# One gathered tile in 56 fetched row by row by SyncE, a pair of chunks ahead

## The diff under test

The last tile of every chunk with b = 1 (tile 27 of 28), in 54 of the 56 pairs, is no longer gathered by GpSimd. SyncE reads its 128 senders into `sender_list` a pair earlier, ScalarE multiplies them by 512 into `offset_list`, and SyncE loads these byte offsets into registers, 16 at a time, and issues one transfer of 512 B for each edge into `stage`, in four parts (rows 0 to 31, 32 to 47, 48 to 79, 80 to 127) at four places of its turn. In the next pair ScalarE copies `stage` into the tile's place in `rows[1][1]`, and VectorE waits for that copy beside the gathers. The two base loads of a chunk become one, and the first receivers of all chunks are read once into `window_node` in SBUF, in place of reads from HBM for every window.

```diff
 NODE_GROUPS = NODE_TILES // NG
 SHORT = NODE_TILES - NODE_GROUPS * NG
 RING = 4
+SP_ROWS = 128
+ROW_BYTES = 4 * FEAT
+SHARING = CHUNKS // 2 - 2
 
 
 LAG = 18
...
         left_col = [sb(f"left_col{b}", [P, V], I32) for b in range(2)]
         window_off = [sb(f"window_off{b}", [P, 1]) for b in range(2)]
         idx = [sb(f"idx{b}", [P, V], I32) for b in range(2)]
+        sender_list = sb("sender_list", [1, P], I32)
+        offset_list = sb("offset_list", [1, P], I32)
+        window_node = sb("window_node", [1, CHUNKS], I32)
+        stage = sb("stage", [P, FEAT])
         one_hot = [sb(f"one_hot{b}", [P, V, WINDOW]) for b in range(2)]
         square = sb("square", [P, 3, V])
         norm2 = sb("norm2", [P, V])
...
         tail_loaded = sem("tail_loaded")
         tail_saved = sem("tail_saved")
 
-        LOADS_PER = 6
+        LOADS_PER = 5
 
         def each_chunk(eng, body):
 
...
 
         def loaded_count(k, at):
 
-            return 16 * LOADS_PER * (k + 1) + (16 if at == CHUNKS - 1 else 0)
+            return 16 * LOADS_PER * (k + 1) + (32 if at == CHUNKS - 1 else 0)
 
         def last_tiles(at, h):
 
...
 
         block = ctx.enter_context(nc.Block())
 
+        table_bytes = table.rearrange("n f -> (n f)").bitcast(U8)
+
+        def in_stage(at):
+
+            return at is None or 1 <= at // 2 <= SHARING
+
+        def stages_next(at):
+
+            return at is None or at // 2 + 1 <= SHARING
+
+        def by_pool(k, b, h):
+
+            return 16 * (HALF_V - 1) * k + 16 if b == 1 and h == 1 else 16 * HALF_V * k
+
+        def fetch_rows(eng, engine, signal, first, end):
+
+            for j in range(first, end, 16):
+                _, offsets = nc.values_load_multi_w_load_instructions(
+                    offset_list[0:1, j:j + 16], engines=[engine], min_val=0, max_val=(NODES - 1) * ROW_BYTES,
+                    skip_runtime_bounds_check_because="an edge's sender is a node")
+                for i, offset in enumerate(offsets):
+                    eng.dma_start(stage[j + i:j + i + 1, :].bitcast(U8),
+                                  table_bytes[bass.ds(offset, ROW_BYTES)].rearrange("(a f) -> a f", a=1))\
+                       .then_inc(signal, 16)
+
         @block.sync
         def _(sp):
+            def fetch(first, end):
+                fetch_rows(sp, mybir.EngineType.SP, sp_gathered, first, end)
+
+            def load_senders(k):
+
+                sp.dma_start(sender_list[0:1, :], src2[bass.ds((2 * k + 1) * V + V - 1, 1), :])\
+                  .then_inc(senders_loaded, 16)
+
             def load_rows(k, b, at):
                 c = 2 * k + b
                 n = T + LAST_B if at == CHUNKS - 1 else V
...
                 sp.dma_start(attr_row[b][0:n, :, :].rearrange("t p c -> t (p c)"),
                              attr2[bass.ds(first, n), :]).then_inc(done, 16)
                 with nc.allow_non_contiguous_dma(reason="one receiver to every partition"):
-                    for s in range(2):
-                        sub0 = dst_flat[:, bass.ds(c * CHUNK + s * SUB, 1)]
-                        sp.dma_start(base[b][:, s:s + 1], sub0.broadcast_to([P, 1])).then_inc(done, 16)
+                    if at != CHUNKS - 1:
+                        firsts = dst_flat[:, bass.ds(c * CHUNK, CHUNK)].rearrange("a (s n) -> a s n", n=SUB)[:, :, 0]
+                        sp.dma_start(base[b][:, :], firsts.broadcast_to([P, 2])).then_inc(done, 16)
+                    else:
+                        for s in range(2):
+                            sub0 = dst_flat[:, c * CHUNK + s * SUB:c * CHUNK + s * SUB + 1]
+                            sp.dma_start(base[b][:, s:s + 1], sub0.broadcast_to([P, 1])).then_inc(done, 16)
                 if at != CHUNKS - 1:
                     r = r_flat[bass.ds(c * CHUNK, CHUNK)].rearrange("(g j) -> g j", g=16)
                     sp.dma_start(r_in[b][0:16, :], r).then_inc(done, 16)
...
                          x.rearrange("n f -> (n f)").rearrange("(a b) -> a b", a=P)).then_inc(sums_started, 16)
             sp.dma_start(node_sum[NODES:NODES + P, :], zeros[:, :]).then_inc(sums_started, 16)
 
-            def window_at(c):
-                first_node = sp.value_load(dst_flat[0:1, bass.ds(c * CHUNK, 1)], min_val=0, max_val=NODES - 1)
-                return node_sum[bass.ds(first_node, P), :]
-
-            def save_window(c):
-                window = window_at(c)
+            with nc.allow_non_contiguous_dma(reason="the first receiver of each chunk"):
+                first_of = dst_flat[0:1, 0:(CHUNKS - 1) * CHUNK].rearrange("a (c n) -> a c n", n=CHUNK)[:, :, 0]
+                sp.dma_start(window_node[0:1, 0:CHUNKS - 1], first_of).then_inc(nodes_loaded, 16)
+                sp.dma_start(window_node[0:1, CHUNKS - 1:CHUNKS],
+                             dst_flat[0:1, (CHUNKS - 1) * CHUNK:(CHUNKS - 1) * CHUNK + 1]).then_inc(nodes_loaded, 16)
+            for ring in range(RING):
+                sp.wait_ge(proj_saved[ring], 16 * (NODE_GROUPS // RING) + (32 if ring == 0 else 0))
+            sp.wait_ge(nodes_loaded, 32)
+            sp.sem_inc(turn_open, 1)
+
+            def windows(c, n):
+
+                _, nodes = nc.values_load_multi_w_load_instructions(
+                    window_node[0:1, bass.ds(c, n)], engines=[mybir.EngineType.SP], min_val=0, max_val=NODES - 1)
+                return [node_sum[bass.ds(node, P), :] for node in nodes]
+
+            def save_window(c, window):
                 sp.wait_ge(window_added, c + 1)
                 sp.dma_start(window, new_sum[:, :]).then_inc(window_saved, 16)
 
...
                     sp.dma_start(ln_in[b][:, :], node_sum[bass.ds((c - LAG) * P, P), :]).then_inc(ln_loaded[b], 16)
                 if has_next(at, 2):
                     load_rows(k + 1, b, None if at is None else at + 2)
+                if b == 0 and stages_next(at):
+                    load_senders(k + 1)
                 sp.wait_ge(left_ready, c + 1)
                 n = T + LAST_B if at == CHUNKS - 1 else V
                 sp.dma_start(leftover[:, bass.ds(c * V, n)], left_col[b][:, 0:n]).then_inc(left_saved[b], 16)
+                if b == 1 and stages_next(at):
+                    fetch(48, 80)
                 if norms:
                     sp.wait_ge(turn_ln[4], c - LAG + 1)
                     sp.dma_start(out[bass.ds((c - LAG) * P, P), :], ln_out[b][:, :]).then_inc(ln_saved[b], 16)
+                if stages_next(at):
+                    if b == 0:
+                        sp.wait_ge(offsets_ready, k + 1)
+                        sp.sem_inc(turn_open, 1)
+                        fetch(0, 32)
+                    else:
+                        fetch(80, SP_ROWS)
                 if from_chunk(at, 1):
-                    save_window(c - 1)
-                window = window_at(c)
-                if from_chunk(at, 1):
+                    before, window = windows(c - 1, 2)
+                    save_window(c - 1, before)
+                    if b == 0 and stages_next(at):
+                        fetch(32, 48)
                     sp.wait_ge(window_saved, 16 * c)
                 else:
+                    window, = windows(0, 1)
                     sp.wait_ge(sums_started, 32)
+                    if stages_next(at):
+                        fetch(32, 48)
                 sp.dma_start(old_sum[:, :], window).then_inc(window_read, 16)
 
             each_chunk(sp, chunk)
-            save_window(CHUNKS - 1)
+            save_window(CHUNKS - 1, *windows(CHUNKS - 1, 1))
 
 
             sp.wait_ge(window_saved, 16 * CHUNKS)
...
 
                         pool.sem_inc(rows_free, 1)
                     for v in last_tiles(at, h):
+                        if b == 1 and in_stage(at) and v == V - 1:
+                            continue
                         at_end = at == CHUNKS - 1 and h == 1 and v - HALF_V >= END_PARTS[1][0]
                         pool.indirect_dma_start(rows[b][h][:, v - h * HALF_V, :], None, table[:, :],
                                                 bass.IndirectOffsetOnAxis(ap=idx[b][:, v:v + 1], axis=0))\
...
                     cast_rows(*after(k, b, 2), None if at is None else at + 2)
                 if has_next(at):
                     silus(c + 1, nxt[1], 1)
+                if b == 0 and in_stage(at):
+                    act.wait_ge(sp_gathered, 16 * SP_ROWS * k)
+                    act.wait_ge(msg_ready, 4 * k)
+                    nc.scalar.activation(rows[1][1][:, HALF_V - 1, :], stage[:, :], ACT.Copy).then_inc(staged, 1)
+                if b == 0 and stages_next(at):
+                    act.wait_ge(senders_loaded, 16 * (k + 1))
+                    nc.scalar.activation(offset_list[0:1, :], sender_list[0:1, :], ACT.Copy, scale=float(ROW_BYTES))\
+                      .then_inc(offsets_ready, 1)
 
             def deviation(signals, n):
 
...
             act.wait_ge(const_step, CONST_STEPS)
             silus(0, 0, 0)
             silus(0, 0, 1)
+            for ring in range(RING):
```

(18 more changed lines are left out.)

## The computation

```python
xs = s @ W_up0 / sqrt(32)                 # s, v: scalar and vector features of the nodes
xv = einsum('nmc,mk->nkc', v, W_up1) / sqrt(32)
emb = radial_embedding(edge_weight)       # 8 gaussians of the edge's length
w = (silu(silu(emb @ w0 + b0) @ w1 + b1) @ w2 + b2).reshape(-1, 4, 32)
ss, vv = xs[senders], xv[senders]         # the gather
m0 = w[:, 0] * ss
m1 = w[:, 1][:, :, None] * ss[:, :, None] * Y1[:, None, :]   # Y1 = sqrt(3) * unit edge vector
m2 = w[:, 2][:, :, None] * vv
m3 = w[:, 3] * (einsum('emc,ec->em', vv, Y1) / sqrt(3))
msg_s = segment_sum(concat([m0, m3]), receivers)
msg_v = segment_sum(concat([m1, m2]), receivers)
out = concat([msg_s @ W_out0, msg_v @ W_out1]) / 8 / 16      # per node
result = layernorm(x + out)
```

## Where the time went without the edit

| | before |
|---|---|
| median of 3 runs | 3986.66 us |
| profiled execution, its own time | 3986.56 us |
| its span | 3984.8 us |
| PE busy | 3115.0 us (78%) |
| DVE busy | 2668.8 us (67%) |
| ACT busy | 1534.4 us (39%) |
| POOL busy | 2953.5 us (74%), x3141 |
| HBM read and written | 241.29 MB and 28.21 MB |
| mean granted clock of TensorE | 0.886 |

### One profiled run, no edit

How to read it: one execution, slowest core, us unless ns; L and a number is a source line. 1 busy time by engine, 2 the same in 40 slices (tenths; PEclk the granted TensorE clock), 3 DMA queues, 4 the chain that set the end, 5 groups by cost and what they waited for, 6 DMA issues and landing times. The chain is left out here.

```text
span 3984.8 us, 57568 instructions
## 1 busy us (share of the span) xinstructions
PE 3115.0 (78%) x15285; PEld 2152.8 (54%) x15508; DVE 2668.8 (67%) x6621; ACT 1534.4 (39%) x2441; POOL 2953.5 (74%) x3141
## 2 busy tenths in 40 slices
PE   6777877777778778787877777777777788787776
PEld 5555555555555555555555555555555555555554
DVE  5666666667666666766666676666676667666666
ACT  3333323443434344343334433434443433443432
POOL 3777777777777777777777777777777777777775
PEclk8988888898889888888889888988888988888988
DMA  7222222222222222222222222222222222222221
GB/s 224 57 60 60 60 59 58 64 64 63 63 63 63 62 64 63 63 64 63 62 63 63 64 63 64 62 62 63 64 64 63 63 63 62 64 63 63 64 64 52
DMA packets 253887, 263.71 MB, mean 66 GB/s; under 512 B 113469, under 2 KB 203730, under 8 KB 253730
## 3 DMA queue, kind: packets, MB, share of 16 engines
q0 software_dynamic: 100000, 205.00, 19.0%
q1 hardware_dynamic: 140944, 51.98, 5.1%
q10 hardware_dynamic: 12914, 6.40, 0.5%
HBM read 241.29 MB, written 28.21 MB: 68 GB/s over the span
## 5 line engine op out<-in xcount | busy, mean ns | idle before, releaser
L545 POOL DMA_INDIRECT rows<-projected,idx x3125 | 2948.9, 944 | 986.1 <-issue 952.2
L671 PE MATMUL w_ps<-w_diag,h 128*128 128x256 f32 x3136 | 952.9, 429 | 451.2 <-DVE msg L1131 443.4
L865 ACT ACTIVATE h<-hid_ps,bias 128x448 f32<-128x448 f32 x896 | 567.4, 633 | 896.0 <-PE hid_ps L652 445.4
L648 PE MATMUL hid_ps<-emb,w_groups 128*128 128x224 f32 x1792 | 557.1, 485 | 314.1 <-DVE emb L1050 296.9
L692 PE MATMUL win_ps<-msg,one_hot 128*64 128x256 f32 x6250 | 799.9, 388 | 0.0
L1110 DVE TENSOR_TENSOR dot<-rows,own_ps 128x1344 f32<-128x1344 f32 (+1 forms) x225 | 346.8, 1541 | 601.0 <-DMA rows<-projected,idx 600.4
L671 PEld LDWEIGHTS w_ps<-w_diag,h 128*128 128x128 f32 x3136 | 666.5, 219 | 149.6 <-issue 36.7
L648 PEld LDWEIGHTS hid_ps<-emb,w_groups 128*128 128x128 f32 x1792 | 469.5, 271 | 413.1 <-issue 348.8
L692 PEld LDWEIGHTS win_ps<-msg,one_hot 128*64 128x64 f32 x6250 | 400.4, 136 | 472.6 <-issue 326.3
L1041 DVE TENSOR_TENSOR one_hot<-iota_base,row_ps 128x1792 f32<-128x1792 f32 x112 | 226.4, 2021 | 392.3 <-PE win_ps L692 382.4
L1122 DVE TENSOR_TENSOR msg<-w_ps,rows 128x256 f32<-128x256 f32 (+1 forms) x896 | 345.2, 385 | 176.1 <-PE w_ps L671 176.1
(11 more groups left out here) (126 smaller groups left out, 2462.7 us busy)
## 6 DMA issues: line engine op xcount, KB each, us to landing
rows<-projected,idx POOLq DMA_INDIRECT x3125, 2.5
old_sum<-node_sum SPq DMA_DIRECT2D x112, 64.0 KB
node_sum<-new_sum SPq DMA_DIRECT2D x112, 64.0 KB
ln_in<-node_sum SPq DMA_DIRECT2D x98, 64.0 KB, 1.9
node_sum<-in_x SPq DMA_DIRECT2D x1, 6250.0 KB
out_nodes<-ln_out SPq DMA_DIRECT2D x97, 64.0 KB
x_ring<-in_x ACTq DMA_DIRECT2D x24, 256.0 KB, 4.4
projected<-proj SPq DMA_DIRECT2D x24, 256.0 KB, 4.4
```

The source lines that it names most:

```text
L545: pool.indirect_dma_start(rows[b][h][:, v - h * HALF_V, :], None, table[:, :], bass.IndirectOffsetOnAxis(ap=idx[b][:, v:v + 1], axis=0))\
L648: last = nc.tensor.matmul(bank[:, j * GROUP:(j + 1) * GROUP], w0_groups[:, q, :, :].rearrange("p s f -> p (s f)"), emb[:, :], start=True, ...
L671: last = nc.tensor.matmul(bank[:, 2 * P * j:2 * P * (j + 1)], h2[b][:, t * P:(t + 1) * P], w2_diag[:, :], start=False, stop=j == len(pairs ...
L865: nc.scalar.activation(to[:, i * HCOL:(i + 1) * HCOL], hid_ps[n % 2][:, 0:HCOL], ACT.Silu, bias=bias01[:, layer:layer + 1]).then_inc(hid_c ...
```

## A guess before measuring

The prediction took GpSimd's gathers to bound the kernel at 69.9 us a pair. SyncE's queue would take over at 59 + 13 = 72 us, about 2.1 us more in 54 pairs: 3987 + 113 = 4100 us, range 3916 to 4370 us.

## Timing with the edit

The edit cost 11.5% of the run time.

| | before | after |
|---|---|---|
| median | 3986.46 us | 4446.52 us (4444.8 to 4449.85) |
| ratio to before | | 1.1153, 95% interval 1.1139 to 1.1167 |
| span of the profiled execution | 3984.8 us | 4443.0 us |
| mean granted clock of TensorE | 0.886 | 0.864 |

What follows compares the result with a forecast made beforehand.

Steps and rivals of the forecast that it cites:

- What bounds the kernel before: Where the change acts, GpSimd's indirect gathers set the pace: 1.25 us each, 56 of them making 69.9 us a pair of chunks.
- The forecast's floor: If nothing else became the limit, one gather less in 54 pairs: 68.6 us a pair, 67 us less, 3919 us.
- That SyncE's queue becomes the limit: With 128 further transfers a pair, SyncE's queue was to set the pace at 72 us a pair, about 2.1 us more.
- The price of a row: One row transfer on SyncE's queue with its register load: about 0.46 us, 59 us a pair for 128 rows.
- The rest of the queue's work: SyncE's other work, about 8 us a chunk at present, was to come to some 13 us a pair with the senders' load.
- The step that failed: SyncE's pair was summed as 59 + 13 = 72 us; a late queue was said to delay ln_in, old_sum and next rows.
- ScalarE's two copies: The copies added on ScalarE were to take a fraction of a microsecond and lie in its idle time.

## Afterwards

### Why the direction was right and the size was not

The forecast was slower, 4100 us, with a range of 3916 to 4370 us; the kernel took 4446.5 us, above the range. The main cause of the loss is a closed chain through SyncE's queue and ScalarE: late rows, late loads at the head of SyncE's turn (`ln_in` and the edges' rows), late offsets, late rows. With the same transfers, and only the senders' load and ScalarE's two operations moved ahead of ScalarE's waits for those loads, the kernel took 4016.2 us, so the chain cost 430 us.

- **What bounds the kernel before: right.** GpSimd's gathers at 1.25 us each were named. With the gather taken away and only 112 of the 128 rows fetched in that better order, the kernel took 3920.4 us; with 64 rows in the order of the change, 3920.3 us. Both leave the other edges of the tile their old features. The forecast's floor, 54 x 1.25 = 67 us less, 3919 us, is what was measured.
- **That SyncE's queue becomes the limit: right, but partly by luck.** With GpSimd gathering all 56 tiles beside the new work, one run of the kernel took 4455.2 us, 8.7 us more than the changed one instead of 67, so GpSimd was out of the path. The forecast, however, had the queue's own issues carry it past GpSimd, 72 us against 68.6. With the chain undone a turn took 71.2 us, and 2.5 us of that are a longer pause at the turn of the loop, which the forecast did not have. Without it an estimate from these traces is 71.2 - 2.5 = 68.7 us, level with GpSimd's 68.6. By this estimate the direction came out right through the closed chain and the pause, and the price of the rows by itself would not have given it.
- **The price of a row: somewhat too high.** It was put at 0.46 us with its register load, 59 us a pair, between the queue's own spacings (of which one was read as 0.53 us and is 0.52 in its rows). The trace shows 5.09 us for 16 rows and 1.56 us for their load, 0.416 us a row, 53.2 us a pair.
- **The rest of the queue's work: too low.** It was put at 13 us. In the changed kernel's loop with the layer norm it was 79.5 - 53.2 - 8.7 (wait for the offsets, 384.9 us in 44 turns) = 17.6 us. The pause is in it: from the start of `old_sum` at 2102.28 to `ln_in` at 2105.60 are 3.3 us, against 0.95 us between the same two (2027.20 and 2028.15) at the turn of the loop before. That the two errors nearly cancel, 70.8 us of work against the forecast's 72, is luck.
- **The step that failed: the pair's time was taken as the queue's work, with no wait in it.** The forecast said that a late queue delays `ln_in`, `old_sum` and the next rows in turn, but gave this no time. The offsets that the queue needs were made at the end of ScalarE's chunk, behind its waits for the layer norm and for the edges' rows, both loaded by the same queue. ScalarE's two copies were judged by their duration (0.30 and 0.29 us) and called harmless; their place in ScalarE's order was what cost. The queue stood still for 8.7 us a turn, and 70.8 + 8.7 = 79.5 us.

TensorE's granted clock does not carry the loss: it was 0.884 both with 112 rows in the better order (3920.4 us) and in the kernel before (3987.5 us in the same series), 0.903 with all rows in the better order (4016.2 us), and 0.864 after the change.

Taken together: the gather gave back 67 us, the queue's occupancy took 96 us (4016.2 against 3920.4 us), and the closed chain 430 us: 3987 - 67 + 96 + 430 = 4446 us. Behind the 96 us stand 16 rows fewer and a shorter pause at the turn of the loop, which no run separates.

### What to carry to other kernels

When work moves to a queue that seems idle, first add up its issues for one turn, register loads included, and compare with the turn. Then follow what the new work waits for: if its input is made on an engine that itself waits for something from the same queue, the turn is the length of that closed chain and not the sum of the work, and an operation of 0.3 us must be judged by its place in the order. At such an edge a little on the queue decides: with 16 rows of 128 left out, and with them most of the pause at the turn of the loop, 0.7% slower became 1.7% faster. That kernel does less than the whole work, so it shows where the edge is and is no gain in itself.

### What the hardware showed beside this

**A loop can pay for its own instructions at each turn.** The queue for instructions carried these transfers in the kernel before, after the change, and with 112 rows and the offsets made early:

```profile
q14 instruction: 17, 0.14, 0.0%
```

```profile
q14 instruction: 244, 1.99, 0.1%
```

```profile
q14 instruction: 58, 0.47, 0.0%
```

With 112 rows the gap between the end of the `old_sum` issue and the first issue of the next turn was small in the loop with the layer norm:

```profile
2068.30 0.36 SPq L521 DMA_DIRECT2D old_sum<-node_sum  x1
2069.31 0.28 SPq L386 DMA_DIRECT2D sender_list<-in_src  x1
```

That is 2069.31 - 2068.66 = 0.65 us. With 128 rows in the same order it was 2056.25 - 2053.11 = 3.14 us, and with 128 rows in the order of the change 2105.60 - 2102.65 = 2.95 us. That loop jumps back 44 times, and from 760 to 4330 us the changed kernel made 223 of its 244 instruction transfers, 5 a turn. This goes with the Trainium skill, page "Runtime: NRT & Kernel Launch", section "Instruction fetch mechanics": a taken branch whose target is outside the window of loaded instructions has to fetch it before it can go on.

The length of the body does not explain it alone. The first loop, without the layer norm, has the shorter body and jumps back 7 times. With 128 rows its gap was 0.7 us, and with 112 rows, shorter still, it was 354.87 - 349.96 = 4.9 us; 42 of that kernel's 58 instruction transfers fall there, from 118 to 694 us:

```profile
349.59 0.37 SPq L521 DMA_DIRECT2D old_sum<-node_sum  x1
354.87 0.30 SPq L386 DMA_DIRECT2D sender_list<-in_src  x1
```

Gap and transfers go together in every loop here; what makes a loop pay, its place among the instructions perhaps, was not tried.

**Register loads are paid mostly per load, not per register.** SyncE's loads took 0.62 us (median) for one register from HBM before, 0.64 us for two from SBUF, and 1.23 us for 16 from SBUF, 77 ns a register. The Trainium skill, page "Runtime: NRT & Kernel Launch", section "Instruction fetch mechanics", puts a register load at about 200 ns a register even in bulk. These loads of 16 from SBUF took less than half of that.

```profile
L417 SPq TENSOR_LOAD <-in_dst x224: 615/622/1860, 68.2 to 3966.5; - x112
...
L371 SPq TENSOR_LOAD <-offset_list x432: 981/1226/1288, 103.1 to 4320.2; - x144
...
L479 SPq TENSOR_LOAD <-window_node x113: 276/642/733, 116.4 to 4424.2; - x113
```

**One-row transfers issue fast.** Their duration on the queue was 0.228 us (median of 6912), against 0.32 to 0.38 us for `src_row`, `dst_row` and `attr_row` in the same trace. From one to the next it was 5.09 / 16 = 0.32 us.
